# Two attention layers with gated networks on eight cores: weight loads issued behind the maxima rows, and a new order for the first and the last head

## What was changed

For head 0, VectorE does each tile's sine right behind its cosine, and its sum one tile later; the low halves of q (tiles 2 and 3 of the rotation) go from GpSimd to VectorE, and GpSimd waits for all four before head 1. TensorE's one wait for both low halves of V moves from before unit -1 to the score tiles 1 and 2 of head 0, which reuse their banks. For head 15, score tile 6 goes ahead of context 0, and score tile 7 ahead of contexts 1 to 3. In the second attention the three weight loads are issued one by one, each behind one of the first three maxima rows.

```diff
@@ gpsimd
-                for i in range(4):
+                for i in range(2):
                     rope_low(pool, 0, 0, i)
+                pool.wait_ge(qk_ready, 4)
                 for v in range(NU):
                     turn_unit(v)
@@ tensor, score(u, b, p)
                     if p == 0:
                         pe.wait_ge(qk_ready, 4 * u + 4)
+                    if u == 0 and p in (1, 2):
+                        pe.wait_ge(v_ready, p)
@@ tensor, unit(u)
+                    if u == NU - 1:
+                        score(u, b, 7)
                     if exists(u):
                         context(u, b, 1)
                         context(u, b, 2)
                         context(u, b, 3)
+                    if 0 <= u < NU - 1:
                         score(u, b, 7)
...
                     if exists(u + 1):
                         score(u + 1, 1 - b, 5)
+                        if u == NU - 2:
+                            score(u + 1, 1 - b, 6)
                         context(u + 1, 1 - b, 0)
-                        score(u + 1, 1 - b, 6)
+                        if u < NU - 2:
+                            score(u + 1, 1 - b, 6)
...
                 c.keep_clock(pe, 1, 11)
-                pe.wait_ge(v_ready, 2)
                 pe.wait_ge(first.selected, 3)
@@ vector
                 cosine(0, 0)
+                rope_sine(dve, 0, 0)
                 cosine(0, 1)
+                rope_sum(dve, 0, 0)
+                rope_sine(dve, 0, 1)
                 cosine(0, 2)
-                rope_sine(dve, 0, 0)
-                rope_sum(dve, 0, 0)
+                rope_sum(dve, 0, 1)
+                rope_sine(dve, 0, 2)
                 cosine(0, 3)
-                for i in (1, 2, 3):
-                    rope_sine(dve, 0, i)
-                    rope_sum(dve, 0, i)
+                rope_sum(dve, 0, 2)
+                rope_sine(dve, 0, 3)
+                rope_sum(dve, 0, 3)
+                rope_low(dve, 0, 0, 2)
+                rope_low(dve, 0, 0, 3)
                 vals_lo(0, 0, 0)
                 vals_lo(0, 0, 1)
@@ RawWeights
-    def load(self, sp):
+    def load(self, sp, which=range(3)):
 
         full, rest = self.width // P, self.width % P
-        for j in range(3):
+        for j in which:
@@ attention_1, sync
-                raw1.load(sp)
                 for g in range(G1):
                     sp.wait_ge(mrow_ready, g + 1)
                     sp.dma_start(qd[MAX_ROW:MAX_ROW + 1, g, :], mrow[:, g % 2, :]).then_inc(max_set[g % 2], 16)
+                    if g < 3:
+                        raw1.load(sp, [g])
```

## The computation

```python
x = x + layernorm(attention_0(layernorm(x)))   # 16 heads of 128, rotary, causal, S = 1024
x = x + layernorm(ffn_0(layernorm(x)))         # ternary weights, width 704, sigmoid gate
x = x + layernorm(attention_1(layernorm(x)))   # 32 query heads of 8, 8 key heads, rotary, causal
x = x + layernorm(ffn_1(layernorm(x)))         # width 1024, silu gate

def attention_0(h):
    q, k = rope(heads(h @ Wq.T + bq)), rope(heads(h @ Wk.T + bk))
    v = heads(h @ Wv.T + bv)
    w = softmax(where(causal, q @ k.T / sqrt(128), min))
    return merge(w @ v) @ Wo.T + bo
```

## The kernel as it stood

| | |
|---|---|
| time, median of 3 runs | 644.92 us (644.21 to 645.58) |
| the profiled execution: its time, span of its slowest core | 647.43 us, 645.4 us |
| PE, DVE, ACT, POOL busy, share of the span | 89%, 81%, 66%, 66% |
| 31 to 45 us: PE busy, POOL busy, granted clock | 12.02 of 14 us, 12.66 of 14 us, 0.76 |
| 45 to 70 us: PE busy, POOL busy, granted clock | 21.04 of 25 us, 23.42 of 25 us, 0.93 |
| 70 to 100 us: PE busy, granted clock | 29.90 of 30 us, 1.00 |
| 515 to 533 us: PE busy, granted clock | 12.08 of 18 us, 0.51 |
| 533 to 600 us: PE busy, DVE busy, granted clock | 63.60 and 47.24 of 67 us, 1.00 |
| GpSimd's split of the last weights | scale from 526.85 us, 16.64 us; high 5.95 us; low from 549.37 us, 12.59 us |
| small copies `a_x_own<-x` of 32 KB, issue to landing | 1.9 us |

### Profiler output for the unedited kernel

The page is one execution under the profiler, slowest core; times in us unless marked ns, Lnnn a source line. Parts: engine busy times, 40 slices in busy tenths (PEclk is TensorE's granted clock), DMA queues, the critical chain, the costliest instruction groups (busy, mean ns, idle before and its releaser), DMA issues. The chain is left out here.

```text
span 645.4 us, 14345 instructions; the slowest of 8 cores (638.4 to 645.4 us)
## 1 busy us (share of the span) xinstructions
PE 573.3 (89%) x5412; PEld 401.0 (62%) x5412; DVE 523.7 (81%) x1019; ACT 426.8 (66%) x794; POOL 429.0 (66%) x371
## 2 busy tenths in 40 slices
PE   6797999999999999999998998768898669999796
PEld 6445677776777777776776776555566524444385
DVE  5858899999989999999999998676688767776255
ACT  4679688888788878787787875524645415655533
POOL 1499889999989998998998972007905399800010
PEclk9989899999999999999999998887999859999998
DMA  8826457556676657666564455625000150000000
GB/s 242 255 46 119 90 121 128 122 112 120 115 112 128 132 94 128 124 115 107 120 110 87 89 111 96 108 50 126 2 1 10 46 159 1 1 2 1 0 2 17
DMA packets 165398, 57.22 MB, mean 89 GB/s; under 512 B 155537, under 2 KB 161746, under 8 KB 165330
## 3 DMA queue, kind: packets, MB, share of 16 engines
q1 hardware_dynamic: 165330, 56.31, 43.1%
HBM read 18.00 MB, written 0.26 MB: 28 GB/s over the span
## 5 line engine op out<-in xcount | busy, mean ns | idle before, releaser
L726 PE MATMUL psum<-a_pt,a_v_hi 128*128 128x128 f16 x1152 | 114.6, 222 | 6.6 <-DMA a_pt<-a_halves_big 6.0
L1022 DVE TENSOR_REDUCE a_nmax<-psum 128x1 f32<-128x1024 f32 (+7 forms) x128 | 95.7, 749 | 20.3 <-PE psum L710 19.5
L726 PE MATMUL psum<-a_pt,a_v_lo 128*128 128x128 f16 x576 | 103.7, 222 | 0.0
L726 PEld LDWEIGHTS psum<-a_pt,a_v_hi 128*128 128x128 f16 x1152 | 94.0, 99 | 14.6 <-issue 7.5
L533 POOL TENSOR_TENSOR a_swp<-a_swp,a_sin 128x512 f32<-128x512 f32 x60 | 80.2, 1337 | 18.3 <-ACT a_swp L830 18.3
L541 POOL TENSOR_TENSOR a_rope<-a_swp,a_cosd 128x512 f32<-128x512 f32 x60 | 87.2, 1454 | 3.7 <-POOL a_swp L533 0.2
L874 ACT ACTIVATE psum<-psum,a_nmax 128x1024 f32<-128x1024 f32 (+1 forms) x64 | 58.5, 915 | 19.4 <-DVE a_nmax L1022 19.3
L2034 ACT ACTIVATE a_prob<-psum 128x1024 f32<-128x1024 f32 (+3 forms) x64 | 39.3, 653 | 39.1 <-PE psum L1993 22.1
L1017 DVE TENSOR_TENSOR a_halves_big<-psum,a_halves_big 128x1024 f16<-128x1024 f32 (+1 forms) x64 | 64.5, 1007 | 0.1
L709 PE MATMUL psum<-a_k_hi,a_q_hi 128*128 128x384 f16 (+1 forms) x192 | 64.2, 335 | 0.0
L709 PE MATMUL psum<-a_k_lo,a_q_hi 128*128 128x384 f16 (+1 forms) x192 | 64.2, 334 | 0.0
(11 more groups left out here) (297 smaller groups left out, 1653.0 us busy)
## 6 DMA issues: line engine op xcount, KB each, us to landing
a_w_raw<-in_L_attn_Wqkv_dram SPq DMA_DIRECT2D x16, 384.0 KB, 3.6
a_wo_raw<-in_L_attn_Wo_dram SPq DMA_DIRECT2D x1, 2048.0 KB
f_raw<-in_L_ffn_w_dram SPq DMA_DIRECT2D x2, 704.0 KB, 7.4
x<-in_x_dram SPq DMA_DIRECT2D x2, 512.0 KB, 5.7
a_pt<-a_halves_big SPq DMA_TRANSPOSE x64, 4.3
a_pt<-a_halves_small SPq DMA_TRANSPOSE x64, 3.0
a_rope_tab<-in_rope_dram SPq DMA_DIRECT2D x1, 1024.0 KB, 10.3
f_raw<-in_L_ffn_w_gate_dram SPq DMA_DIRECT2D x1, 1024.0 KB, 5.6
```

Of the source, the lines that this page charges most:

```text
L726: last = pe.matmul(dst, vv[:, b, j, :], turned_block(p, part, j), start=(j == 0 and m == 0), stop=(j == BLOCKS[p] - 1 and m == 2))
L1022: dve.tensor_reduce(nmax[:, b, p:p + 1], scores_row(p), AX.X, ALU.max, negate=True).then_inc(max_done, 1)
```

## Timing with the edit

Faster: a run takes 1.2% less time than it did.

The changed kernel takes 638.72 us (637.51 to 638.86, 4 runs) against 645.25 us (644.21 to 645.87, 4 runs) before: ratio 0.9883, 95% interval 0.9863 to 0.9903. The ratio is worth 7.5 us (0.0117 x 645.25), its interval 6.3 to 8.8 us; the two medians differ by 6.5 us. In some executions the cores of one die show a lower granted clock and the time is some per cent longer: all ratios and medians in this document leave those executions out. The profiled execution took 638.63 us; its slowest core, core 1, spans 636.8 us and the shortest 628.7 us.

A forecast was written before the change was run, and what follows sets the result against it. The prediction took TensorE as the bound, 99% busy between three stretches where it waits. Savings of 4 + 2.5 + 3.3 = 9.8 us, less about 1 us given back to queues, gave 636.0 us, range 631 to 641.

The forecast's parts named there:

- the start would give 4 us: Start, head 0: scores some 5 us sooner, clock likely kept up; counted as 4 us because GpSimd is freed only 3 us sooner.
- the discount: Start: GpSimd, nearly full in the next units, is freed about 3 us sooner, so 4 us counted, not 5 plus half-clock time.
- the gain is kept where TensorE is busy: Between the three touched stretches TensorE is 99% busy, so time saved in them should stay saved.
- the last head's order would give 2.5 us: End of first attention: TensorE waits 2.01 and 2.16 us, ScalarE 4.08 us; last two softmaxes start sooner, counted as 2.5 us.
- the row first would give 3.3 us: Second attention: first maxima row waits behind three 1 MB loads; issued first, scores begin near 523.5 us, 3.3 us gained.
- the displaced split of the weights costs little: Second attention: GpSimd's weight splitting (35 us) moves back some 22 us, ending near 584 us, before the last stage at 610.
- The 1 us taken off for new waits: Whole kernel: about 1 us of the 9.8 us sum given back to queues between units.
- The strongest way to slower: Rotations on VectorE collide with GpSimd, V's low half no sooner; displaced splitting slows VectorE's second-attention scans: 647 us; slower 0.03.

## Looking back

### Why the prediction was right, and where it was wrong

The prediction was 636.0 us, 631 to 641, faster; 638.72 us came. The direction held, and the start was the largest piece as forecast; the 8.9 us forecast were 7.5 us. That the sum came out so near is in part luck: one term was too small by 2.1 us, the two others too large by 1.5 and 1.9 us. The main cause of the measured gain is the start: with the rotation order and the moved wait for V alone, and the rest as before, the kernel took 0.9905 (0.9886 to 0.9925) of the time before, 6.1 us.

**That the start would give 4 us: under-sized, 6.1 us.** The prediction's picture was that a projection which does not need the low half of V fills TensorE's wait of 4.43 us, that the clock then stays up, and that head 0's scores begin some 5 us sooner. It was right in its parts: they began 5.3 us sooner in the mean of the cores. q and k of head 0 were expected complete near 29.3 us on core 5; in the changed kernel GpSimd, which waits for just that, goes on at 29.25 us on that core. The projection fills the gap, and the granted clock from 24 to 38 us is 1.00 on all cores, before 0.76 to 0.88. What failed is the discount: "GpSimd, nearly full in the next units, is freed only about 3 us sooner, so I count 4". GpSimd was freed 3.4 us sooner, as expected, and yet head 0's first maximum came 6.0 us and head 15's 6.5 us sooner: its release does not hold the heads back. With the wait for V moved and 15 idle products (matmuls whose results nobody reads) put into the gap, and GpSimd released as late as before, 3.6 us were gained (1.8 to 5.4); with GpSimd released 3.4 us sooner and the wait for V kept, 1.3 us (interval down to nothing). The half clock that the prediction left out of the sum is in the 6.0 us as well: 4.0 us of them are TensorE's idle time, 2.0 us its products at full clock (1.3 us the projection, 0.7 us head 0's first scores). How the timed 6.1 us divide between the two is not shown.

**Why both halves are needed.** The wait for V's low half moved behind the projection, and nothing else, gave nothing (ratio 1.0006): TensorE then stood idle for 3.84 us behind the projection in place of 4.43 us in front of it, and its scores ran at half clock again. Only both together, a projection to fill the gap and q and k 3.4 us sooner, leave a gap of 0.3 to 0.8 us. The granted clock goes with it: 5.6 us of half-clock time between 24 and 44 us before, 5.4 us with the moved wait alone, 3.2 us with the new rotation order alone, 0.9 us with both (in the whole change 2.6 us, from later spells). Score products step by 0.43 us at the lower level (1.2 GHz) and by 0.22 us at the upper (2.4 GHz). The Trainium skill, "TensorE: Matmul & The Clock Gate", section "Wait — 56ns, not 53.3ns?", gives 426.7 ns and about 216 ns for this width; the trace agrees with its 0.43 and 0.22 us.

**That the gain is kept where TensorE is busy: held.** The first maximum of head 0 came 6.0 us sooner, that of head 15 6.5 us. The prediction's "between them it is 99% busy" is true of the stretch it was read from (29.90 of 30 us), but in the second attention TensorE was busy for 63.60 of 67 us, which is 95%.

**That the last head's order would give 2.5 us: wrong step.** "The order change starts the last two softmaxes 2 to 4 us sooner" was near the truth, the last maximum came 2.0 us sooner; but the end of the stage hangs on them only in small part. The prediction added up waits that do not end last. The longest one, TensorE's 3.24 us for the low half of the second (last) contexts, it left out, and that wait is still there. The low half is made by VectorE behind the residual's statistics and sums, which follow the output product of the fourth tile: from the statistics to the stage's last sum it is 11.6 us in the mean before and 11.7 us after, whatever the softmax did. With the last head's order changed alone the stage's last sum came 0.8 us sooner and the time fell by 1.0 us, interval from 2.3 us faster to no difference. A wait on TensorE for a transposed tile (2.16 us) was read as a gap that could be saved; it is still there with 2.29 us.

**That the row first would give 3.3 us: right mechanism, over-sized.** The three weight loads issued behind the first rows of maxima, with nothing else changed, gave 1.4 us (0.3 to 2.5 us). The size was read from the slowest core, where the row's reader began 5.9 us behind the row's issue. Counted from the making of the row, 0.3 us earlier, the mean of the eight cores was 4.7 us, from 3.0 to 6.2 us, and 2.8 to 3.0 us after. The Trainium skill, "DMA: Bandwidth & Descriptors", section "Queues, rings and completion order", says that an engine's descriptors are consumed in the order of their ring; the trace agrees: with 3 MB ahead of the 2 KB row, its reader began 0.1 to 0.3 us behind the landing of the last load on seven of eight cores, and with the row ahead 2.4 to 2.7 us behind its issue on all.

**That the displaced split of the weights costs little: held.** It began 14.5 us later and not 22 us, ended at 576.3 us on core 1, and the second attention from its second row to its last took 60.5 us in the mean, before 60.4 us. The 1 us taken off for new waits was not found as a separate loss: the three pieces timed alone add up to 8.5 us (6.1, 1.0 and 1.4 us) and all of them together give 7.5 us, inside the intervals.

**The strongest way to slower** (rotations colliding on VectorE with GpSimd, so that V is no sooner) did not come. One sine took 1.65 us and not 0.68 us while GpSimd worked beside it, but on core 5 of the kernel before three operations of the same rotations took 1.52 to 1.64 us, and in the changed kernel, on the same core, two. Counted from the idle products that TensorE runs ahead of head 0's scores, V's low half was complete after 5.5 us in place of 7.0 us, and it was no longer waited for.

### What to carry to other kernels

An idle gap of a few microseconds on TensorE costs its length and then the slower products behind it (here 4.4 us, and 2.0 us up to head 0's first maximum): price both, and ask whether a change closes the gap or only moves it. Two changes may be worth nothing and 1.3 us each alone and 6.1 us together. At the end of a stage follow the chain back from the last instruction instead of adding up waits. And take a wait from all cores, not from the slowest alone: the one behind the loads was 3.0 to 6.2 us.

### What the hardware showed that was not expected

Moving a 4 us gap behind six products left the time as it was, and filling the moved gap with 15 useless products took 3.6 us off it. With the wait for V alone, a second half-clock spell came from 44.4 us on on core 5, behind a wait of only 1.18 us and a stretch that TensorE had spent in part idle. Such later spells come and go from core to core (45 to 70 us: 0.93 before on core 5, 0.86 after on core 1). With the start changed alone the three cores that had one reached head 2 at 57.7 to 59.3 us, the five without at 55.9 to 57.1 us; by head 15 the two groups overlap (366.5 to 368.7 and 364.6 to 369.3 us), so what such a spell costs in the end is not shown.
